# Attention and feed-forward block on one Trainium2 core: batch 0's loads, masks and conditioning reordered, and the output projection made from a rounded part and a remainder

## The chip, the cores and the metric

The kernel runs on one core of one Trainium2 chip. The metric is the device time of one execution in microseconds, as the median of several runs. Beside it there is one execution under the hardware profiler, whose span and rows are what the text below reads.

## The reference

Four batches (B = 4) of 512 tokens (S) with 256 features (D), 16 heads of 16. Cut to what is computed:

```python
x = rotate(x, theta, phi)                      # groups of four features turned by two angles
emb = silu(sin_emb(timestep)) @ W_ada + b_ada
scale, shift = split(emb[:, None, :], 2)
x = ln(x) * (1.0 + scale) + shift
q = heads(x @ Wq + bq); k = heads(x @ Wk + bk); v = heads(x @ Wv + bv)
scores = q @ k^T / 4 + attention_bias          # bias: (4, 16, 512, 512) float32, 64 MB
scores = where(src_mask, -inf, scores)         # mask: (4, 1, 512, 512), one byte each
ctx = softmax(scores) @ v
x = x + (ctx @ Wo + bo)
h = ln(x) * g2 + beta2
x = x + (gelu2(h @ W1 + b1) @ W2 + b2)         # W1 256x1024, W2 1024x256
```

## The kernel before, in words

The program is written engine by engine, with semaphores between them; each engine's order is the order of its code. A batch of attention has 64 units (`UNITS`). Unit u is one head with one quarter of the queries (128 queries by 512 keys): block `u // 8` is a group of four heads with half of the queries, and within it come head `u % 8 // 2` and query tile `u % 2`. Four units share one load of bias (`LOADS` = 16 loads a batch, each issued as two DMAs of 512 KB into a ring of `RING` = 5 slots).

What a unit needs, by engine:

- **SP** issues all DMAs: the bias loads (`load_bias`, line 481), for batch b + 1 also the store of its q and k parts to DRAM (`store_parts`, line 443) and their way back in stacked form (`stack`, line 412). A DMA that has to wait holds up all that stands behind it on SP.
- **TensorE (PE)**: step u of `batch` issues the q.k product of unit u + 2 (line 1021, bank_s, three banks), where `on_pe` says so also the product that adds the mask (line 1026), then the four transpositions of the probabilities of unit u - 2 (line 1036, bank_t), and every eighth step the product of probabilities and V (line 1048) and the turning back of a finished block (line 1055). A bank_s is free again when VectorE has read it.
- **POOL** adds the mask to the bias of two units at a time (line 558, `ring`), where `on_pe` doesn't give it to TensorE, and has work between loads by tables of load numbers: Newton steps of the root (`low_means`), scaling and shifting X (`scale_x`, `shift_x`), `add_bo` (line 576: b_o onto X), rests of the projected q and k.
- **VectorE (DVE)**: `sum_max` (line 1370) adds product and bias, writes scores and the negative row maximum (`row_low`); `copy_probs` (line 1380) moves three of eight transposed tiles to SBUF.
- **ScalarE (ACT)**: the exponential (line 803) three units behind, and the other five of eight tiles (line 812).

Beside this, in steps given by tables at the top, the engines prepare the next batch: `turn_rows` (`TURN_AT`: X transposed into bank_m, `round_xT` and `split_xT` make a rounded part and a rest in fp32r), four projections of q and k (`SIDE_AT`), two of V (`V_AT`, `values`, line 962). fp32r is the format in which TensorE multiplies float32 words rounded to fewer bits; a product of two parts each is made as the three products in `PAIRS` = (high, high), (high, low), (low, high). Before the change w_q, w_k, w_v, w_1 and w_2 are split so, and w_o isn't: the output projection is a plain float32 product of `ctxT` and `w_o`.

The output projection of the batch before comes in two halves of 256 tokens, at `OUT_AT` = 5 and 14:

```python
if u == at and not first:
    back_turn(b - 1, i)        # PE, L1068: ctx_tok transposed into bank_m
if u == at + 2 and not first:
    project_out(b - 1, i)      # PE, L1077: four products into bank_m
```

ScalarE's `copy_back` (line 823) copies bank_m to `ctxT` in between, and five units after `OUT_AT` VectorE's `residual` (line 1405) adds bank_m to X, then `residual_stats`. Bank_m has one user at a time: the side products and turn_rows use it too.

For the last batch there is no next one: `back_turn` and `project_out` of batch 3 stand at the end of the attention and in the first blocks of the feed-forward. There `feed` runs over 8 blocks of hidden features (line 1142 into four banks, gelu on ScalarE, `gT_parts` split by ScalarE and VectorE, line 1158 into the output banks); `first_hT` and `split_hT` (lines 1465 to 1477) prepare its input.

Ahead of the attention the kernel loads x, makes the embedding, rotates, normalises and projects batch 0; the masks of all batches are read as bytes into the space of `probs` (`load_mask`) and turned by ScalarE into what is added (`masks`, line 742): batch 0 to 2 before unit 0, batch 3 after unit 7 (`MASKS_AT`). During batch 0, ScalarE takes the roots for batches 2 and 3 (`deviations`, at `ROOT_AT`) and normalises rows of batches 1 to 3 (`hat`).

## Time and profile before

| | |
|---|---|
| median of 3 runs | 447.05 us (446.62 to 447.76) |
| the profiled execution: its own time, its span | 446.23 us, 444.4 us |
| mean granted clock of TensorE | 0.999 of full speed |
| busy share of PE, DVE, ACT, POOL | 95%, 78%, 79%, 65% |
| moved by DMA | 102.56 MB, mean 231 GB/s |
| instructions | 9860 |

The span is what the profile shows between first and last instruction; the 1.8 us beside it lie around it. In the page's slices of a fortieth of the span (11.1 us) TensorE is at nine tenths or more from the seventh on, except in the tenth (eight tenths) and the last. The first batch runs from about 34 us (after the preparation) to about 112, the others to about 344, and the feed-forward takes the rest. Matmuls overlap in the rows, since their ends are modelled: how long one holds TensorE is read from start to start.

### The profile page before, as it was taken

How to read it: one execution, taken by the hardware profiler on the slowest of the kernel's cores; microseconds unless marked ns; L12 is line 12 of the kernel's file. 1: busy time of each engine (PE TensorE's matmuls, PEld its weight loads, DVE VectorE, ACT ScalarE, POOL GpSimd, SP SyncE). 2: the span in 40 equal slices, each digit the busy share in tenths (PEclk: the TensorE clock that was granted, in tenths of full speed). 3: DMA queues.
4: the chain of work that ended last, by engine and by line, in shares of the span. 5: the costliest groups of instructions: out<-in, count | busy, mean ns of one | idle time of the engine just before them, and what ended most of it. 6: DMA issues, size and time to landing. Idle time of an engine off the chain costs nothing.

```text
span 444.4 us, 9860 instructions
## 1 busy us (share of the span) xinstructions
PE 422.2 (95%) x3292; PEld 319.8 (72%) x3292; DVE 345.4 (78%) x956; ACT 351.6 (79%) x612; POOL 287.8 (65%) x189
## 2 busy tenths in 40 slices
PE   7777789998999999999999999999999999999997
PEld 5554557775777777777777777776777878878885
DVE  6889599886988988988897898889897683636352
ACT  3689878998987999998898998989998483618170
POOL 0299398999989479985998797579993710020000
PEclk9999999999999999999999999999999999999999
DMA  6979999999999599999989999998913001010101
GB/s 211 328 232 306 353 320 369 290 371 321 344 305 286 172 311 326 275 367 280 251 290 313 339 293 360 315 307 272 375 48 108 1 0 47 1 48 0 48 1 47
DMA packets 71462, 102.56 MB, mean 231 GB/s; under 512 B 4726, under 2 KB 38006, under 8 KB 71414
## 3 DMA queue, kind: packets, MB, share of 16 engines
q1 hardware_dynamic: 71410, 101.96, 73.0%
q8 instruction: 26, 0.43, 0.4%
q14 instruction: 22, 0.18, 0.1%
...
## 4 chain that ended last, share of the span: by engine, by line
PE 68%; DVE 9%; DMA 7%; ACT 5%; issue 4%; SPq 3%; POOL 3%; ACTq 0%; DVEq 0%
PE bank_t L1036 18%; PE bank_c L1048 11%; PE bank_s L1021 9%; PE bank_t L1142 6%; DMA ring<-in_fside_Bx16xSxS 5%; PE bank_m L952 4%; POOL ring L558 3%; PE bank_c L1158 3%; PE bank_m L1158 3%; PE bank_m L1077 2%; PE bank_m L962 2%; PE bank_s L1142 2%; PE bank_s L1026 2%; DMA term_rows<-parts 2%; ACT scores L803 2%
## 5 line engine op out<-in xcount | busy, mean ns | idle before, releaser
L558 POOL TENSOR_TENSOR ring<-ring,mask_add 128x1024 f32<-128x1024 f32 x94 | 198.8, 2145 | 28.0 <-DMA ring<-in_fside_Bx16xSxS 28.0
L1370 DVE CUSTOM_DVE_ANT_0 scores<-bank_s,ring 128x512 f32<-128x512 f32 x256 | 170.5, 685 | 35.6 <-PE bank_s L1021 20.4
L803 ACT ACTIVATE scores<-scores,row_low 128x512 f32<-128x512 f32 x256 | 178.0, 725 | 15.2 <-DVE row_low L1370 14.7
L1036 PE MATMUL bank_t<-cst,scores 128*128 128x128 f32 x1024 | 154.1, 273 | 5.1 <-ACT probs L812 4.3
L1036 PEld LDWEIGHTS bank_t<-cst,scores 128*128 128x128 f32 x1024 | 126.3, 141 | 38.5 <-ACT scores L803 9.3
L1021 PE MATMUL bank_s<-stack_k,stack_q 96*128 96x512 bf16 x256 | 98.1, 383 | 5.0 <-DVE row_low L1370 2.8
L812 ACT ACTIVATE probs<-bank_t 128x512 f32<-128x512 f32 x160 | 94.8, 593 | 5.9 <-PE bank_t L1036 5.4
L1380 DVE COPY probs<-bank_t 128x512 f32<-128x512 f32 x96 | 65.9, 686 | 0.6 <-PE bank_t L1036 0.6
L1048 PE MATMUL bank_c<-probs,V 128*32 128x256 f32 x1024 | 61.9, 382 | 0.4 <-issue 0.4
L888 ACT ACTIVATE g_now<-bank_t,b_col 128x512 f32<-128x512 f32 x24 | 16.5, 689 | 37.4 <-PE bank_t L1142 35.5
L1048 PEld LDWEIGHTS bank_c<-probs,V 128*32 128x32 f32 x1024 | 30.2, 109 | 22.1 <-issue 5.8
L1021 PEld LDWEIGHTS bank_s<-stack_k,stack_q 96*128 96x128 bf16 x256 | 24.9, 97 | 24.0 <-DVE row_low L1370 15.3
L1493 DVE TENSOR_TENSOR gT_parts<-g_now,gT_parts 128x512 fp32r<-128x512 f32 x32 | 23.7, 757 | 22.2 <-ACT gT_parts L879 22.1
L704 POOL TENSOR_TENSOR X<-X,b_row 128x1024 f32<-128x1024 f32 x4 | 10.2, 2558 | 41.1 <-DVE V_next L1352 33.7
L1142 PE MATMUL bank_t<-hT_parts,w_parts 128*128 128x512 f32 x144 | 34.8, 393 | 0.0
L1142 PEld LDWEIGHTS bank_t<-hT_parts,w_parts 128*128 128x128 f32 x144 | 26.7, 188 | 5.5
L1026 PE MATMUL bank_s<-mask_add,ident_half 128*128 128x512 bf16 x68 | 25.8, 380 | 0.0
L1158 PE MATMUL bank_c<-w_parts,gT_parts 128*128 128x512 f32 x64 | 23.8, 408 | 1.3 <-DVE o_sb L1488 1.3
L1158 PE MATMUL bank_m<-w_parts,gT_parts 128*128 128x512 f32 x64 | 22.8, 395 | 0.0
L450 POOL TENSOR_TENSOR parts<-qk_rest,parts 128x512 bf16<-128x512 f32 x12 | 13.9, 1161 | 13.2 <-ACT parts L774 13.2
L1370 DVE DVE_READ_ACCUMULATOR2_ANT row_low<- 128x1 f32 x256 | 21.3, 83 | 0.0
L879 ACT ACTIVATE gT_parts<-g_now 128x512 fp32r<-128x512 f32 x32 | 19.5, 623 | 0.0
...
## 6 DMA issues: line engine op xcount, KB each, us to landing
ring<-in_fside_Bx16xSxS SPq DMA_DIRECT2D x128, 512.0 KB, 7.2
...
probs<-in_x SPq DMA_DIRECT2D x4, 512.0 KB, 8.0
...
```

The costliest lines, as they stand in the source:

```text
L558: pool.tensor_tensor(src, src, mask_add[:, bass.ds(b * NT + q, 2), :], ALU.add).then_inc(masked, 1)
L803: act.activation(scores[:, u % NSC, :], scores[:, u % NSC, :], ACT.Exp, scale=-1.0, bias=row_low[:, u % NSC:u % NSC + 1]).then_inc(exped, 1)
L812: act.activation(probs_of(u), t_bank(b, u)[:, :].rearrange("p (k q) -> p k q", k=NT), ACT.Copy)\
L1021: mm = pe.matmul(s_bank(b, u)[:, :], stack_q[:, g % 2, j, P * q:P * q + P], stack_k[:, g % 2, j, :], start=True, stop=not on_pe(b, u))
L1026: mm = pe.matmul(s_bank(b, u)[:, :], ident_half[:, :], mask, start=False, stop=True)
L1036: mm = pe.transpose(t_bank(b, u)[:, P * k:P * k + P], scores[:, u % NSC, P * k:P * k + P], ident)
L1048: mm = pe.matmul(bank_ctx[VW * j:VW * j + VW, :], V[:, k, 4 * (blk // 2) + j, :], probs[:, blk % 2, j, k, :], start=(k == 0), stop=(k == N ...
L1142: mm = pe.matmul(ff_bank(f)[:, :], w1_parts[:, i, c, P * f:P * f + P], hT_parts[:, j, c, :], start=(c == 0 and n == 0), stop=(c == NC - 1 ...
L1158: pe.matmul(bank[:, :], gT_parts[:, 0, f, P * t:P * t + P], w2_parts[:, f, :, :].rearrange("p i d -> p (i d)"), start=(f == 0), stop=False)
L1370: dve.tensor_tensor_reduce(out=scores[:, u % NSC, :], in0=s_bank(b, u)[:, :], in1=ring[:, slot_of(b, c), u % 4 // 2, u % 2, :], scale=-1.0 ...
L1380: dve.tensor_copy(probs_of(u), t_bank(b, u)[:, :].rearrange("p (k q) -> p k q", k=NT)).then_inc(copied_dve, 1)
L1493: dve.tensor_tensor(gT_parts[:, 1, f, :], g_now[:, f % 4, :], gT_parts[:, 0, f, :], ALU.subtract)\
```

## The change

It has two halves.

**The output projection.** `w_o` is loaded raw into the space of `w_ada_sb`, rounded by ScalarE at unit 44 of batch 0 into `w_o_parts[0]`, and POOL makes the remainder at load 13 (`w_o_parts[1]`). `copy_back` now writes the rounded part of the turned context, `ctxT_parts[0]`, and a new function of VectorE, `back_rest`, subtracts it from bank_m into `ctxT_parts[1]`, one unit after `OUT_AT`. `project_out` makes twelve fp32r products of 128x256, three for each of the four before, and waits for `back_rest`. It comes three steps after `back_turn`, not two, the residual six units after it, not five; the second half goes from step 14 to 15. `ctxT_parts` holds one half, not both, so `copy_back` waits for the projection of the half before. In the tail `back_rest` of the first half stands behind `split_hT`, and the second half's `project_out` goes from block 2 of the feed-forward to block 3.

**Batch 0 and the tables.** Only the masks of batches 0 and 1 are loaded ahead. Those of 2 and 3 are loaded on SP after the stack of the second group, into the space of `qk_rest` (`NFULL` 3 to 2), and converted at units 17 and 21. The bias loads 4 and 5 are issued ahead of the store of the parts (4 right after 3, 5 after the masks); the wait for the stores behind it is gone, and one for the embedding stands before `w_o`. `add_bo` runs once in each batch at load 7, where it ran for batches 0 and 1 at load 8 of batch 0. The roots and Newton steps of batches 2 and 3 are one call each. In batch 0 `on_pe` gives TensorE two more loads' share of masks, j = 3 in blocks 2 and 3 (four units). `TURN_AT`, `SIDE_AT`, `V_AT` and `HAT2_AT` move by one or two units.

```diff
-HAT_AT, MASKS_AT = [2, 3, 4, 5], 7
+HAT_AT, MASKS_AT = [2, 3, 4, 5], [17, 21]
...
-ROOT_AT, STEP_AT, SCALES_AT = [15, 30], [4, 12], 2
+ROOT_AT, STEP_AT, SCALES_AT = 28, 8, 2
...
-TURN_AT = [[13, 17], [11, 20], [11, 20]]
-SIDE_AT = [23, 30, 38, 42]
+TURN_AT = [[13, 17], [12, 22], [12, 22]]
+SIDE_AT = [25, 32, 39, 43]
 SIDES = [0, 2, 1, 3]
-V_AT = [27, 34]
-NFULL = 3
+V_AT = [29, 36]
+NFULL = 2
 NV = NT // 2
 
...
-OUT_AT = [5, 14]
+OUT_AT = [5, 15]
+WO_HIGH_AT, WO_LOW_AT = 44, 13
...
-HIGH_AT, LOW_AT, V_BIAS_AT = 1, 2, 2
+HIGH_AT, V_BIAS_AT = [2, 1, 1], 2
...
-RESIDUAL_AT = 5
+LOW_BACK_AT, PROJECT_AT, RESIDUAL_AT = 1, 3, 6
...
-HAT2_AT, SCALE2_AT, SHIFT2_AT, ROW_AT = [32, 33, 36, 37], 11, 12, 8
+HAT2_AT, SCALE2_AT, SHIFT2_AT, ROW_AT = [34, 36, 37, 38], 11, 12, 7
...
-FIRST_ON_PE = 2
+FIRST_ON_PE, TWO_ON_PE = 2, [2, 3]
...
-        ctxT = sb("ctxT", [P, NC, S])
+        once = ExitStack()
+        w_ada_sb = sb("w_ada_sb", [P, NC, 2 * D], stack=once)
+        once.close()
+        ctxT_parts = sb("ctxT_parts", [P, 2, NC, HALF], F32R)
         cst = sb("cst", [P, C_ALL])
         w_qk_parts = sb("w_qk_parts", [P, 2, NC, 2 * D], F32R)
         w_v_parts = sb("w_v_parts", [P, 2, NC, D], F32R)
-        w_o = sb("w_o", [P, NC, D])
...
-        w_ada_sb = ctxT[:, :, :]
+        w_o_raw = w_ada_sb[:, :, 0:D]
...
-            return j == ON_PE and blk not in POOL_ALONE[b] or (b == 0 and blk < FIRST_ON_PE)
+            return j == ON_PE and blk not in POOL_ALONE[b] or b == 0 and (blk < FIRST_ON_PE or j == 3 and blk in TWO_ON_PE)
...
-            load_mask(1, B, 1)
+            load_mask(1, 2, 1)
...
             load_bias(0, 3, first=True)
+            load_bias(0, 4, first=True)
             stack(sp, 0, 1, first=True)
+            sp.wait_ge(rest2, NT)
+            sp.wait_ge(cast2, NT)
+            sp.dma_start(late_words.rearrange("p (t k) -> p t k", t=2 * NT),
+                         mask[2:B].rearrange("b o (t p) k -> p (b o t) k", p=P)).then_inc(mask_in[2], 16)
+            load_bias(0, 5)
             store_parts(sp, 0, 1)
-            load_bias(0, 4, first=True)
-            sp.dma_start(w_o[:, :, :], wo.rearrange("(c p) n -> p c n", p=P)).then_inc(rows_in, 16)
+            sp.wait_ge(emb_done, B)
+            sp.dma_start(w_o_raw, wo.rearrange("(c p) n -> p c n", p=P)).then_inc(rows_in, 16)
             sp.dma_start(bo_row[:, :], bo.rearrange("(o n) -> o n", o=1).broadcast_to([P, D])).then_inc(rows_in, 16)
             sp.dma_start(b1_col[:, :], b1).then_inc(rows_in, 16)
             sp.dma_start(g2_col[:, :], g2).then_inc(rows_in, 16)
             sp.dma_start(beta2_col[:, :], beta2).then_inc(rows_in, 16)
-            for i in range(2):
-                sp.wait_ge(stored[i], stored_before(1))
-
             def batch(b, last):
                 for c in range(RING, LOADS + RING):
+                    if b == 0 and c == RING:
+                        continue
...
+                    if b == 0 and c == WO_LOW_AT:
+                        pool.wait_ge(wo_high, 1)
+                        pool.tensor_tensor(w_o_parts[:, 1, :, :], w_o_raw, w_o_parts[:, 0, :, :], ALU.subtract).then_inc(wo_split, 1)
+                    if b == 0 and c == STEP_AT:
+                        low_means(2 * NT, TILES, 3)
...
-                    if not last and c == ROW_AT:
+                    if c == ROW_AT:
                         if b == 0:
                             pool.wait_ge(rows_in, 16 * 5)
-                            add_bo(0)
-                        add_bo(b + 1)
+                        add_bo(b)
                     for n, at in enumerate(SIDE_AT):
...
+                raw = early_raw[:, lo:hi, :] if hi <= 2 * NT else late_raw[:, lo - 2 * NT:hi - 2 * NT, :]
+                act.activation(mask_add[:, lo:hi, :], raw, ACT.Copy, scale=MASKED).then_inc(mask_done, 1)
...
-                act.wait_ge(wo_done, b * 2 + FREE_1)
-                act.activation(ctxT[:, :, HALF * i:HALF * i + HALF],
+                act.wait_ge(wo_done, b * 2 + i + FREE_1)
+                act.wait_ge(wo_split, 1)
+                act.activation(ctxT_parts[:, 0, :, :],
                                bank_m[:, :].rearrange("p (c n) -> p c n", c=NC), ACT.Copy).then_inc(back_out, 1)
 
...
-                    if first and u == MASKS_AT:
-                        masks(1, 3 * NT, TILES)
-                    if first and u in ROOT_AT:
-                        of = 2 + ROOT_AT.index(u)
-                        deviations(NT * of, NT * of + NT, of + 1)
+                    if first and u in MASKS_AT:
+                        lo = 2 * NT + NT * MASKS_AT.index(u)
+                        masks(2, lo, lo + NT)
+                    if first and u == WO_HIGH_AT:
+                        act.wait_ge(rows_in, 16 * 5)
+                        act.activation(w_o_parts[:, 0, :, :], w_o_raw, ACT.Copy).then_inc(wo_high, 1)
+                    if first and u == ROOT_AT:
+                        deviations(2 * NT, TILES, 3)
                     if first and u in HAT_AT:
                         hat(NT + HAT_AT.index(u))
...
-                pe.wait_ge(back_out, b * 2 + i + 1)
+                pe.wait_ge(back_low, b * 2 + i + 1)
                 for q in range(2):
                     for c in range(NC):
-                        at = P * (2 * i + q)
-                        mm = pe.matmul(bank_m[:, D * q:D * q + D], ctxT[:, c, at:at + P], w_o[:, c, :],
-                                       start=(c == 0), stop=(c == NC - 1))
+                        for n, m in PAIRS:
+                            mm = pe.matmul(bank_m[:, D * q:D * q + D], ctxT_parts[:, m, c, P * q:P * q + P], w_o_parts[:, n, c, :],
+                                           start=(c == 0 and (n, m) == PAIRS[0]), stop=(c == NC - 1 and (n, m) == PAIRS[-1]))
                 mm.then_inc(wo_done, 1)
 
...
-                        if u == at + 2 and not first:
+                        if u == at + PROJECT_AT and not first:
...
-                    if first and f == 2:
+                    if first and f == 3:
...
+                if s == NT:
+                    dve.wait_ge(mask_done, B)
...
+            def back_rest(b, i):
+                dve.wait_ge(back_out, b * 2 + i + 1)
+                dve.tensor_tensor(ctxT_parts[:, 1, :, :], bank_m[:, :].rearrange("p (c n) -> p c n", c=NC), ctxT_parts[:, 0, :, :],
+                                  ALU.subtract).then_inc(back_low, 1)
+
...
+                        if u == at + LOW_BACK_AT and not first:
+                            back_rest(b - 1, i)
                         if u == at + RESIDUAL_AT and not first:
                             residual(b - 1, i)
...
             split_hT(0, first=True)
+            back_rest(B - 1, 0)
             denominator(B - 1, HALVES - 1)
             divide(B - 1, HALVES - 1)
-            for i in range(2):
-                residual(B - 1, i)
-                residual_stats(B - 1, i)
+            residual(B - 1, 0)
+            residual_stats(B - 1, 0)
+            back_rest(B - 1, 1)
+            residual(B - 1, 1)
+            residual_stats(B - 1, 1)
             normalise(1)
```

How the rows lie now, at the places that are spoken of below. **TensorE, batch 1, steps 5 to 8**: L1021 is the q.k product, L1036 the transposed probabilities, `bank_m<-w_o,ctxT` the projection. Before:

```order
L1068 MATMUL bank_m<-cst,ctx_tok 128x128 x4
L1021 MATMUL bank_s0<-stack_k,stack_q 128x512
L1036 MATMUL bank_t2<-cst,scores 128x128 x4
L1021 MATMUL bank_s1<-stack_k,stack_q 128x512
L1036 MATMUL bank_t0<-cst,scores 128x128 x4
L1077 MATMUL bank_m<-w_o,ctxT 128x256 x4
L1021 MATMUL bank_s2<-stack_k,stack_q 128x512
L1026 MATMUL bank_s2<-mask_add,ident_half 128x512
L1036 MATMUL bank_t1<-cst,scores 128x128 x4
```

And with the change (L1039, L1054, L1095 in their place):

```order
L1086 MATMUL bank_m<-cst,ctx_tok 128x128 x4
L1039 MATMUL bank_s0<-stack_k,stack_q 128x512
L1054 MATMUL bank_t2<-cst,scores 128x128 x4
L1039 MATMUL bank_s1<-stack_k,stack_q 128x512
L1054 MATMUL bank_t0<-cst,scores 128x128 x4
L1039 MATMUL bank_s2<-stack_k,stack_q 128x512
L1044 MATMUL bank_s2<-mask_add,ident_half 128x512
L1054 MATMUL bank_t1<-cst,scores 128x128 x4
L1073 MATMUL bank_c<-cst,ctx_raw 128x128 x2
L1095 MATMUL bank_m<-w_o_parts,ctxT_parts 128x256 x12
```

The projection stands one step later, behind the turned block (L1073), as one row of twelve products for one of four.

**VectorE, batch 1, units 6 to 8**: ISA at L1370 (then L1390) is `sum_max` of units 6, 7 and 8 with its reading of the row maximum, in brackets are the semaphores waited for. Before:

```order
L1370 ISA scores,row_low<-bank_s1,ring 128x512 [waits turned,masked,qk_done]
L1370 ISA row_low 128x1
L1370 ISA scores,row_low<-bank_s2,ring 128x512 [waits turned,masked,qk_done]
L1370 ISA row_low 128x1
L1370 ISA scores,row_low<-bank_s0,ring 128x512 [waits turned,masked,qk_done]
```

And with the change:

```order
L1390 ISA scores,row_low<-bank_s1,ring 128x512 [waits turned,masked,qk_done]
L1390 ISA row_low 128x1
L1422 TENSOR_TENSOR ctxT_parts<-bank_m,ctxT_parts 128x512 [waits back_out]
L1390 ISA scores,row_low<-bank_s2,ring 128x512 [waits turned,masked,qk_done]
L1390 ISA row_low 128x1
L1390 ISA scores,row_low<-bank_s0,ring 128x512 [waits turned,masked,qk_done]
```

`ctxT_parts<-bank_m,ctxT_parts` is `back_rest`; it waits for ScalarE's `copy_back` and stands in front of the sum of unit 7.

**SP, batch 0**, from the fourth load on. Before (`term_rows<-parts` is the last of the six stores, L481 a bias load in two DMAs):

```order
L481 DMA ring<-in_fside_Bx16xSxS_0 128x2x512 x2
L412 DMA stack_q<-term_rows 96x4x512
...
L443 DMA term_rows<-parts 128x512
L481 DMA ring<-in_fside_Bx16xSxS_0 128x2x512 x2
L498 DMA w_o<-in_L1_cond_Wo 128x2x256
...
L481 DMA ring<-in_fside_Bx16xSxS_0 128x2x512 x6
```

And with the change (L489 is the bias load, L507 the late masks):

```order
L489 DMA ring<-in_fside_Bx16xSxS_0 128x2x512 x4
L420 DMA stack_q<-term_rows 96x4x512
L420 DMA stack_k<-term_rows 96x4x512
L507 DMA qk_rest<-in_mask_Bx1xSxS_bk0 128x8x128
L489 DMA ring<-in_fside_Bx16xSxS_0 128x2x512 x2
...
L451 DMA term_rows<-parts 128x512
L512 DMA w_ada_sb<-in_L1_cond_Wo 128x2x256
...
L489 DMA ring<-in_fside_Bx16xSxS_0 128x2x512 x4
```

Two bias loads (four DMAs) stand ahead of the stack where one stood, then come the masks and a third load, and only then the stores.

## Rows read from the trace of the kernel before

**Rows 1.** The page, part 1: busy time and share of the span by engine
```profile
PE 422.2 (95%) x3292; PEld 319.8 (72%) x3292; DVE 345.4 (78%) x956; ACT 351.6 (79%) x612; POOL 287.8 (65%) x189
```

**Rows 2.** Windows: length, busy us of PE, PEld, DVE, ACT, POOL, PEclk, DMA, GB/s
```profile
37.15:49.98 12.83, 9.10 (x56) 5.46 (x54) 10.58 (x32) 12.83 (x21) 9.47 (x8) 1.00 1.05 330
49.98:61.00 11.02, 9.12 (x82) 6.13 (x82) 6.38 (x17) 7.88 (x16) 6.19 (x10) 1.00 1.02 357
61.00:100.00 39.00, 39.00 (x345) 29.14 (x345) 35.00 (x101) 36.72 (x68) 36.78 (x25) 1.00 1.07 335
100.00:112.00 12.00, 10.36 (x89) 6.80 (x88) 8.42 (x28) 9.94 (x18) 12.00 (x8) 1.00 1.05 321
112.00:180.00 68.00, 67.92 (x605) 51.26 (x604) 59.83 (x169) 61.92 (x112) 58.11 (x29) 1.00 0.90 290
```

**Rows 3.** Timeline, PE, batch 1, steps 5 to 8: start, us, engine, line
```profile
122.63 0.60 PE L1068 MATMUL bank_m<-cst,ctx_tok 128*128 128x128 f32 x4
...
123.94 0.60 PE L1036 MATMUL bank_t<-cst,scores 128*128 128x128 f32 x4
124.38 1.89 PE L1077 MATMUL bank_m<-w_o,ctxT 128*128 128x256 f32 x8
126.11 0.38 PE L1021 MATMUL bank_s<-stack_k,stack_q 96*128 96x512 bf16 x1
126.33 0.38 PE L1026 MATMUL bank_s<-mask_add,ident_half 128*128 128x512 bf16 x1
```

**Rows 4.** Timeline, PE, batch 1: before and after one V projection
```profile
159.02 0.60 PE L1036 MATMUL bank_t<-cst,scores 128*128 128x128 f32 x4
...
160.92 0.39 PE L1021 MATMUL bank_s<-stack_k,stack_q 96*128 96x512 bf16 x1
```

**Rows 5.** Timeline, DVE, ACT, batch 1, units 5 to 7; tile xT_low
```profile
122.39 0.69 DVE L1370 CUSTOM_DVE_ANT_0 scores<-bank_s,ring 128x512 f32<-128x512 f32 x1 [0.55 <-PE bank_s L1021]
...
123.27 0.60 ACT L823 ACTIVATE ctxT<-bank_m 128x512 f32<-128x512 f32 x1 [1.16 <-PE bank_m L1068]
...
L1298 DVE TENSOR_TENSOR xT_low<-bank_m,xT_high x7: 678/684/686, 17.6 to 221.6; 128x512 fp32r<-128x512 f32 x7
```

**Rows 6.** Timeline, ACT, batch 1, second copy_back
```profile
135.44 0.60 ACT L823 ACTIVATE ctxT<-bank_m 128x512 f32<-128x512 f32 x1
```

**Rows 7.** Timeline, DVE, then the chain that ended last, in the tail
```profile
342.03 1.29 DVE L1477 TENSOR_TENSOR hT_parts<-hT,hT_parts 128x512 fp32r<-128x512 f32 x2
...
342.82 1.93 PE bank_m L1077 x8
...
346.92 1.39 PE bank_t L1142 x6
...
366.13 0.49 PE bank_c L1158
```

**Rows 8.** Timeline, ACT, batch 0, after unit 7
```profile
43.63 1.90 ACT L742 ACTIVATE mask_add<-probs 128x2048 bf16<-128x2048 uint8 x1
```

**Rows 9.** Batch 0: chain, SP's timeline, DMA issued at 53.8, PE's timeline
```profile
46.99 7.16 DMA ring<-in_fside_Bx16xSxS
...
52.52 3.97 SPq L481 DMA_DIRECT2D ring<-in_fside_Bx16xSxS  x6
...
ring<-in_fside_Bx16xSxS SPq DMA_DIRECT2D x1, 512.0 KB, 7.2
...
67.96 0.38 PE L1021 MATMUL bank_s<-stack_k,stack_q 96*128 96x512 bf16 x1
```

**Rows 10.** POOL's timeline in batch 0; one line of the groups view
```profile
70.53 2.15 POOL L558 TENSOR_TENSOR ring<-ring,mask_add 128x1024 f32<-128x1024 f32 x1 [1.64 <-DMA ring<-in_fside_Bx16xSxS]
72.65 4.74 POOL L576 TENSOR_TENSOR X<-X,bo_row 128x1024 f32<-128x1024 f32 x2
...
105.41 14.75 POOL L558 TENSOR_TENSOR ring<-ring,mask_add 128x1024 f32<-128x1024 f32 x7
...
L711 POOL TENSOR_TENSOR w_parts<-w_raw,w_parts 128x512 fp32r<-128x512 f32 x4 | 5.0, 1307 | 0.0
```

44 lines of the change are left out of this document (22 added, 22 removed).

## The prediction

> **What bounds the kernel now.** I read the page first for the busiest engine: TensorE is busy 95% of the span [rows 1]. A share that high can hide stages with other limits, so I cut the time up into windows next [rows 2]. The reader is to see three things there. From 61 to 100 and from 112 to 180 us TensorE is busy in all but 0.1 us: in this steady part time is TensorE's work, and any wait that is put in front of it is time lost. In batch 0 it isn't: it is idle 3.7 us between 37.15 and 49.98 (ScalarE is busy the whole 12.8 us), 1.9 us up to 61, and 1.6 us from 100 to 112, where POOL is busy all 12 us. Third, the DMA engines are at a share above 1 in all three stretches of batch 0. So the change's first half works where there are some 7.3 us to win, and its second half (the projection) works where there is nothing idle to hide in.
>
> **The projection's price on TensorE.** In the timeline one half of a projection, four float32 products in eight records, holds TensorE from 124.38 to 126.11, 1.73 us [rows 3]. The changed one has twelve products of 128x256 in reduced form, which is what one V projection has today. It lies between two other steps: a transposition holds TensorE for 0.44 us (123.94 to the projection at 124.38 [rows 3]), so it runs from 159.02 + 0.44 to 160.92, 1.46 us [rows 4]. So a half gives back **0.27 us**, eight of them 2.2 us.
> The Trainium skill ("FP8 and Floating Point Precision", TensorE Precision Notes) has true float32 make four passes, which would leave three quarters of 1.73, 1.30 us, and make the eight halves give 3.4 us in place of 2.2. The trace doesn't bear that out for this shape: the V block shows 0.12 us a product.
>
> **The wait it adds, first half (steps 5 to 8 of a batch).** Before, back_turn at step 5 starts at 122.63 and ScalarE copies the bank at 123.27 [rows 3, 5]; the projection starts at 124.38 without a wait. Now VectorE must make the rest after that copy. Its price is that of the same form, xT_low from bank_m, 684 ns alone [rows 5], and some 0.61 from start to start in a full queue, as two of the kind last 1.29 together [rows 7]. VectorE's order puts it at u = 6, ahead of the sum of unit 7. That sum runs at 122.39 today, before the copy has even begun [rows 5]; behind the rest it can start only at 123.27 + 0.60 + 0.04 + 0.61 = 124.52, and its row_low is out at 125.2. TensorE needs it for the q.k product of unit 10, the first thing of step 8, and with the projection gone from step 7 step 8 comes at 124.38. It stands 0.87 us. Less the 0.27 this costs **0.6 us**, in batches 1, 2 and 3: 1.8.
>
> **Second half (steps 15 to 18).** ScalarE is late here: its copy_back starts at 135.44, after copy_ctx [rows 6]. In the new order exp(15) comes in between, so I put the copy at about 136.4 (pushed on also by the first wait), the rest at 137.0 to 137.65, the sum of unit 17 out at 138.3. Step 18 would be there at 137.7 in the same shifted time, so TensorE stands some 0.7, less 0.27: 0.45 in batches 1 and 2. Batch 3 has no next batch to prepare, VectorE and ScalarE are freer, and steps 16 and 17 about cover the chain: a gain of 0.1. Between 0.27 given back (all covered) and 1.1 lost (ScalarE one more unit late) both ends stay open. Steady part: 1.8 + 0.9 - 0.1 = **+2.6 us**.
>
> **The tail.** TensorE's first projection of batch 3 starts at 342.82 [rows 7]. The rest is queued behind split_hT, whose two instructions hold VectorE from 342.03 to about 343.25 [rows 7]; it is ready at 343.97. TensorE waits 1.15 and gets 0.27 back: 0.9 late. Then project_out(3, 1) moves behind one more block of the feed-forward, 1.39 us as the one at 346.92 [rows 7]. The critical chain runs from this projection through the residual in VectorE's queue to TensorE's third output block at 366.13 [rows 7], so its delay isn't absorbed: 0.9 + 1.4 - 0.27 = **+2.0 us**.
>
> **Batch 0, what goes.** Mask conversion at u = 7 takes ScalarE 1.9 us from 43.63 on, in the stretch that ScalarE sets [rows 8]; it goes, and so does another before unit 0. The latter wins nothing: ScalarE then waits for POOL's low_mean anyway. The bias of load 4 is issued at 46.99, after six stores, and takes 7.16 us to land [rows 9]; POOL's mask add and units 16 to 19 wait for it, about the 1.9 idle us of the second window. Issued straight after load 3, it lands by some 48, and these go too. Up to here 1.9 + 1.9 and a bit: 4 us by unit 20.
> **What takes it back.** The queue. DMA is full [rows 2], so a transfer lands when what was issued ahead of it is through. Load 6 (units 24 to 27) is issued at about 53.8, in the middle of the six transfers from 52.52, and lands 7.2 us on, at 60.9 [rows 9]. In the new order the same transfers stand ahead of it, and 0.5 MB of masks more: at 330 GB/s [rows 2] 1.6 us. It lands at 62.5, is masked by POOL (2.15) at 64.7, and unit 24's sum is out at 65.4. TensorE stands ready for step 25 at 62.6 (67.96 today [rows 9], less the side projection that it has by then behind it, 1.4, less the 4 won) and waits 2.8 us. A gain of 1.2 us is left of the 4. Late masks at u = 17 and 21 (1.9 each) fall into this wait and cost nothing; without it they would be seen. Four mask products more on TensorE (0.22 each, the distance of the q.k product and its mask product [rows 3]) cost 0.44, as two fall into the wait.
> POOL: load 8 lands at 70.53 today, plus 1.6: masked at 74.2 [rows 10]. From there to the add of load 14 its queue takes 34.9 us (72.68 to 107.54); it loses both bo adds (4.7) and gets the rest of w_o (1.31) [rows 10]: it is there at 105.7, 1.8 us earlier. Of the 1.6 us idle in the last window most goes. Batch 0 is then held to what POOL wins: **-1.7 us**. Bounds: nothing, if more is queued than I count; 6.4 (7.3 less four products, 0.9) if no queue holds it.
>
> **Small edits.** The rounding of w_o (ScalarE, u = 44, some 0.6) is done 20 us before its first use; should that cover go, 0.6 is seen once. add_bo one per batch: the one that falls into batch 3 takes 2.4 on a POOL that waits for DMA there. NFULL = 2, the side and V steps one to two units later: same work, and SP's store waits at most 0.5 us on POOL. Nothing for these, 0.5 at worst.
>
> **Sum.** +2.6 + 2.0 - 1.7 = +2.9, against the profiled execution's own 446.23: 449.1. That execution lies 0.8 under the median of 447.05, on which the sum gives 449.9. I take the middle, **449.5 us**. About 0.3% (1.3 us) is what a measurement of this kernel can tell from no change.
>
> **Rivals.**
> 1. *The queue in batch 0 delivers in time* (faster). Place: load 6 at unit 24, and POOL at load 14. If load 6 lands before 58.5 and load 14 is masked before 104, TensorE keeps its lead and batch 0 gives 6.4 instead of 1.7: 449.5 - 4.7 = **444.8**. For it: POOL loses a good 9 us of work in batch 0 (two adds of 2.15 and one of bo, and the rest spread better), loads 4 and 5 are out 8 us earlier. Against it: DMA share above 1 throughout [rows 2]. Chance 0.18.
> 2. *It delivers in part*: unit 24 is on time, POOL still sets the end of the batch. 3.3 instead of 1.7: **447.9**, no difference. 0.18.
> 3. *The rest is hidden* (faster): TensorE doesn't stand at steps 8 and 18, because VectorE's lead or a longer step covers the chain. Each of six halves then gives 0.27, and in the tail only the moved block is seen: 4.2 and 1.1 less, **444.2**. The point is whether back_low comes before 124.4 in today's time; the rows give 124.5 and the sum still behind it. 0.09.
> 4. *Batch 0 doesn't do what it is laid out for*: the masks' 0.5 MB and ScalarE's two conversions eat all of it. 449.5 + 1.7 = **451.2**. 0.10.
> My forecast has 0.45; its own range is 448.4 to 451.0.
>
> **How the numbers follow.** Faster: rivals 1 and 3, 0.27. Same: rival 2 and the low edge of the forecast, 0.22. Slower: 0.51. The range takes in rivals 1, 2 and 4 and the bound of the second halves (0.65 more in two batches): 444.5 to 452.0; outside are most of rival 3 and the ends of the terms.
>
> **What would show it.** The new half projection at 1.46 us. In batches 1 to 3 TensorE idle about 0.9 us ahead of the q.k product of unit 10, put down to row_low, and VectorE idle ahead of ctxT_parts until ScalarE's copy. In the tail 1.1 us idle ahead of the first projection, and the gT_parts rests starting 2 us later after it. In batch 0 ScalarE ahead by 1.9 at unit 8, no wait at unit 16, POOL waiting for DMA at load 6 and TensorE for row_low at step 25. It is wrong if that last wait is missing, or if TensorE's busy time from 112 to 336 stays as full as today.

## The result, and the profile after

The changed kernel takes **452.86 us** (median of 5 runs, 448.94 to 453.94) where the kernel before takes 447.05 (446.12 to 447.76): a ratio of 1.0108, with a 95% interval of 1.0063 to 1.0153. It is slower, as forecast; the forecast was 449.5, and 452.86 lies 0.9 us above the upper end of the range. A second series of 6 runs gave 451.68 (448.98 to 452.76), ratio 1.009 (1.0063 to 1.0117). The profiled execution of the first series is its fastest, 448.94 us with a span of 447.2; the sum of the prediction gave 449.1 for an execution of the kind profiled before (446.23). What the other executions lose beside it is looked for below, in batch 0. The kernel before spreads too: 18 executions of it lay between 444.99 and 449.14 us. Part 1 of the page of after, to be read against [rows 1]:

```profile
PE 423.3 (95%) x3328; PEld 320.9 (72%) x3328; DVE 349.4 (78%) x964; ACT 352.6 (79%) x611; POOL 283.5 (63%) x181
```

TensorE is busy 1.1 us more in a span 2.8 us longer. What the 1.1 us are, the row doesn't say, since the ends of matmuls are modelled; the rest of the 2.8 is waiting. Where the time goes shows in the start of `sum_max` of the first unit of a batch on VectorE (its 65th, 129th, ... row of that kind in the timeline). The second execution of the changed kernel is the traced one of the second series (451.88 us):

| stretch | before | after | after, second trace | difference |
|---|---|---|---|---|
| up to batch 1 | 115.17 | 112.56 | 115.57 | -2.61 / +0.40 |
| batch 1 | 76.99 | 78.49 | 78.50 | +1.50 / +1.51 |
| batch 2 | 76.95 | 78.50 | 78.49 | +1.55 / +1.54 |
| batch 3 to its last unit | 67.58 | 67.90 | 67.91 | +0.32 / +0.33 |
| from there to the end | 107.71 | 109.75 | 109.63 | +2.04 / +1.92 |
| span | 444.4 | 447.2 | 450.1 | +2.8 / +5.7 |

All but the first line are the same in both traces to 0.12 us: the steady part and the tail cost 5.4, and batch 0 gives back 2.6 in the one and loses 0.4 in the other. The one trace of the kernel before (446.23 us) is itself 0.8 to 1.0 us under its medians. By medians of the second series batch 0 gives back 0.9 (an estimate: 451.68 - 447.24 - 5.3).

**The steady part.** TensorE's timeline of batch 1, steps 7 to 9, then 16 to 18 (start, length, engine, line, in brackets the idle time ahead and what ended it):

```profile
121.33 0.60 PE L1054 MATMUL bank_t<-cst,scores 128*128 128x128 f32 x4
122.64 0.39 PE L1039 MATMUL bank_s<-stack_k,stack_q 96*128 96x512 bf16 x1 [0.71 <-DVE row_low L1390]
...
123.65 1.66 PE L1095 MATMUL bank_m<-w_o_parts,ctxT_parts 128*128 128x256 f32 x12
125.15 0.39 PE L1039 MATMUL bank_s<-stack_k,stack_q 96*128 96x512 bf16 x1
...
134.75 0.60 PE L1054 MATMUL bank_t<-cst,scores 128*128 128x128 f32 x4
135.95 0.39 PE L1039 MATMUL bank_s<-stack_k,stack_q 96*128 96x512 bf16 x1 [0.60 <-DVE row_low L1390]
...
136.54 1.66 PE L1095 MATMUL bank_m<-w_o_parts,ctxT_parts 128*128 128x256 f32 x12
138.04 0.39 PE L1039 MATMUL bank_s<-stack_k,stack_q 96*128 96x512 bf16 x1
```

To be read against [rows 3, 4]. The q.k product of step 8 has to wait for `row_low`: its start is 122.64 where the transposition at 121.33 with its 0.44 is over at 121.77, 0.87 us. At step 18 it is 134.75 + 0.44 to 135.95, 0.76 us. Batch 2 has the same two waits (idle 0.71 and 0.59 us in the rows), batch 3 has 0.71 and 0.17. The projection now holds TensorE 1.50 us (123.65 to 125.15). VectorE at the first of the two places:

```profile
121.28 0.69 DVE L1422 TENSOR_TENSOR ctxT_parts<-bank_m,ctxT_parts 128x512 fp32r<-128x512 f32 x1 [2.06 <-ACT ctxT_parts L838]
121.89 0.68 DVE L1390 CUSTOM_DVE_ANT_0 scores<-bank_s,ring 128x512 f32<-128x512 f32 x1
122.49 0.08 DVE L1390 DVE_READ_ACCUMULATOR2_ANT row_low<- 128x1 f32 x1
```

VectorE stands idle for 2.06 us in front of the rest (L1422), until ScalarE's copy is done, and the sum that TensorE needs starts behind it at 121.89 and has its maximum out after 122.49.

**The tail**, TensorE and then VectorE, against [rows 7]:

```profile
344.73 1.68 PE L1095 MATMUL bank_m<-w_o_parts,ctxT_parts 128*128 128x256 f32 x12 [1.16 <-DVE ctxT_parts L1422]
...
348.34 3.00 PE L1160 MATMUL bank_t<-hT_parts,w_parts 128*128 128x512 f32 x12
351.18 1.58 PE L1095 MATMUL bank_m<-w_o_parts,ctxT_parts 128*128 128x256 f32 x12
```

```profile
342.79 1.28 DVE L1504 TENSOR_TENSOR hT_parts<-hT,hT_parts 128x512 fp32r<-128x512 f32 x2
343.99 0.68 DVE L1422 TENSOR_TENSOR ctxT_parts<-bank_m,ctxT_parts 128x512 fp32r<-128x512 f32 x1
...
352.80 0.69 DVE L1430 TENSOR_TENSOR X<-bank_m,X 128x512 f32<-128x512 f32 x1 [2.86 <-PE bank_m L1095]
```

The rest (L1422) waits behind the last instruction of `split_hT` until 343.99, TensorE idles 1.16 us ahead of the projection, and the last half's projection comes at 351.18, behind the blocks that begin at 348.34; its residual is at 352.80.

**Batch 0.** POOL's mask adds of loads 4 to 7, in the first trace:

```profile
46.93 2.13 POOL L571 TENSOR_TENSOR ring<-ring,mask_add 128x1024 f32<-128x1024 f32 x1
53.42 2.14 POOL L571 TENSOR_TENSOR ring<-ring,mask_add 128x1024 f32<-128x1024 f32 x1 [4.36 <-DMA ring<-in_fside_Bx16xSxS]
61.21 2.13 POOL L571 TENSOR_TENSOR ring<-ring,mask_add 128x1024 f32<-128x1024 f32 x1 [5.65 <-DMA ring<-in_fside_Bx16xSxS]
64.42 2.15 POOL L571 TENSOR_TENSOR ring<-ring,mask_add 128x1024 f32<-128x1024 f32 x1 [1.08 <-DMA ring<-in_fside_Bx16xSxS]
```

and of loads 5 and 6 in the second trace:

```profile
53.54 2.14 POOL L571 TENSOR_TENSOR ring<-ring,mask_add 128x1024 f32<-128x1024 f32 x1 [4.60 <-DMA ring<-in_fside_Bx16xSxS]
64.02 2.12 POOL L571 TENSOR_TENSOR ring<-ring,mask_add 128x1024 f32<-128x1024 f32 x1 [8.34 <-DMA ring<-in_fside_Bx16xSxS]
```

Load 4 is masked at 46.93, where POOL waited until 54.22 before, and unit 16 starts 4.4 us earlier (52.12 for 56.48). Load 6 comes at 61.21 in the one and at 64.02 in the other: unit 24 is then 1.4 us ahead of before, or 1.4 behind. In windows around it, first trace, then second (columns as in [rows 2]):

```profile
60.00:64.00 4.00, 3.62 (x38) 2.18 (x26) 1.79 (x5) 4.00 (x6) 2.13 (x1) 1.00 1.04 377
64.00:68.00 4.00, 3.90 (x25) 3.11 (x26) 4.00 (x13) 3.58 (x7) 3.58 (x2) 1.00 1.11 262
68.00:72.00 4.00, 3.71 (x45) 2.35 (x44) 3.97 (x16) 3.55 (x8) 1.60 (x2) 1.00 1.07 351
```

```profile
60.00:64.00 4.00, 3.47 (x34) 2.18 (x27) 1.14 (x4) 4.00 (x7) 0.00 (x0) 1.00 0.99 355
64.00:68.00 4.00, 1.79 (x9) 1.01 (x10) 1.73 (x4) 1.71 (x4) 2.85 (x2) 0.89 1.10 293
68.00:72.00 4.00, 4.00 (x19) 3.18 (x18) 3.97 (x17) 3.03 (x6) 3.75 (x2) 0.68 1.09 247
```

In the second TensorE works 1.79 of the 4 us from 64 on (the wait is for row_low, 2.2 us in one piece), and **behind the wait the granted clock is lower**: 0.89 and then 0.68 in the mean of 4 us, part of the time at the lower of its two levels (1.2 GHz). From unit 24 to 32 it takes 11.94 us there (66.28 to 78.22) and 11.20 in the first trace (63.48 to 74.68). So 2.8 us of late load became 3.5 by unit 32, of which 3.0 are left when batch 1 begins. I put the 0.7 down to the clock. Three more traces have the same batch 0 (runs 5, 6 and 12, whose edits begin behind it): two at full clock take 11.21 and 11.21 us for these eight units, the one with a clock of 0.57 takes 12.15.

The wait for row_low is the one that the prediction had put at step 25, at 2.8 us. TensorE at that step, first trace, then second:

```profile
64.57 0.38 PE L1073 MATMUL bank_c<-cst,ctx_raw 128*128 128x128 f32 x2
64.78 0.38 PE L1039 MATMUL bank_s<-stack_k,stack_q 96*128 96x512 bf16 x1
```

```profile
64.44 0.38 PE L1073 MATMUL bank_c<-cst,ctx_raw 128*128 128x128 f32 x2
67.03 0.55 PE L1039 MATMUL bank_s<-stack_k,stack_q 96*128 96x512 bf16 x1 [2.21 <-DVE row_low L1390]
```

In the first trace it isn't there. What stands ahead of it, in both traces, are two waits for ScalarE (`probs`, L826), 1.31 us at 58.41 and 0.48 at 64.10 in the first.

The five traces with this batch 0 don't fall into two kinds. In order of the start of load 6's mask add:

| trace | SP issues load 6 | mask add starts | batch 1 starts |
|---|---|---|---|
| first | 56.61 | 61.21 | 112.56 |
| run 5 | 56.54 | 61.79 | 113.93 |
| run 6 | 57.12 | 62.59 | 114.16 |
| second | 57.04 | 64.02 | 115.57 |
| run 12 | 57.18 | 64.43 | 116.94 |

The later load 6, the later batch 1, over 4.4 us. So one trace of a changed batch 0 against another shows nothing of a microsecond or two at its end; the medians have to carry that. SP's timeline in the first trace shows the way of load 6 (the fourth row):

```profile
42.23 5.46 SPq L489 DMA_DIRECT2D ring<-in_fside_Bx16xSxS  x2
47.79 4.62 SPq L451 DMA_DIRECT2D term_rows<-parts  x6
52.45 0.51 SPq L512 DMA_DIRECT2D w_ada_sb<-in_L_cond_Wo  x1
...
56.61 2.02 SPq L489 DMA_DIRECT2D ring<-in_fside_Bx16xSxS  x4
```

It is issued at 56.61, not at the 53.8 that I had used from before: SP stands 4.09 us in the issue of load 5's first DMA (at 42.23). It then needs 4.6 us from the issue to the mask add in the first trace and 7.0 in the second, not the 8.7 forecast, and the queue isn't full all that time: from 58 to 60 us the DMA share is 0.84 and 0.58 in these two traces.

### The profile page after: what moved, and what is told of

Same layout as the page of the kernel before. It is cut to its first block, busy times and chain, and to the rows that moved or that the text cites. A ratio compares the mean times of both kernels' runs of the same rounds, so it can differ in the third digit from the quotient of the medians.

```text
span 447.2 us, 9934 instructions
## 1 busy us (share of the span) xinstructions
PE 423.3 (95%) x3328; PEld 320.9 (72%) x3328; DVE 349.4 (78%) x964; ACT 352.6 (79%) x611; POOL 283.5 (63%) x181
## 4 chain that ended last, share of the span: by engine, by line
PE 66%; ACT 12%; DVE 11%; issue 7%; POOL 4%; DMA 0%; DVEq 0%; ACTq 0%; SPq 0%; POOLq 0%
PE bank_t L1054 18%; PE bank_c L1066 12%; PE bank_s L1039 9%; PE bank_t L1160 6%; ACT scores L817 4%; PE bank_m L970 3%; ACT probs L826 3%; PE bank_c L1176 3%; PE bank_m L1176 2%; PE bank_m L1095 2%; POOL V L597 2%; PE bank_m L980 2%; PE bank_s L1160 2%; PE bank_s L1044 2%; DVE scores L1390 1%
## 5 line engine op out<-in xcount | busy, mean ns | idle before, releaser
L571 POOL TENSOR_TENSOR ring<-ring,mask_add 128x1024 f32<-128x1024 f32 x92 | 194.9, 2149 | 30.5 <-DMA ring<-in_fside_Bx16xSxS 30.5
L1390 DVE CUSTOM_DVE_ANT_0 scores<-bank_s,ring 128x512 f32<-128x512 f32 x256 | 169.4, 683 | 18.6 <-PE bank_s L1039 10.6
L1054 PE MATMUL bank_t<-cst,scores 128*128 128x128 f32 x1024 | 153.9, 273 | 6.5 <-ACT probs L826 5.5
L1054 PEld LDWEIGHTS bank_t<-cst,scores 128*128 128x128 f32 x1024 | 126.7, 141 | 39.3 <-ACT scores L817 10.9
L1039 PE MATMUL bank_s<-stack_k,stack_q 96*128 96x512 bf16 x256 | 98.3, 384 | 3.8 <-DVE row_low L1390 3.5
L826 ACT ACTIVATE probs<-bank_t 128x512 f32<-128x512 f32 x160 | 94.4, 590 | 5.1 <-PE bank_t L1054 4.6
L1039 PEld LDWEIGHTS bank_s<-stack_k,stack_q 96*128 96x128 bf16 x256 | 24.9, 97 | 22.6 <-DVE row_low L1390 14.2
L1044 PE MATMUL bank_s<-mask_add,ident_half 128*128 128x512 bf16 x72 | 27.4, 380 | 0.0
L1390 DVE DVE_READ_ACCUMULATOR2_ANT row_low<- 128x1 f32 x256 | 21.2, 83 | 0.0
```

The costliest lines, as they stand in the source:

```text
L571: pool.tensor_tensor(src, src, mask_add[:, bass.ds(b * NT + q, 2), :], ALU.add).then_inc(masked, 1)
L826: act.activation(probs_of(u), t_bank(b, u)[:, :].rearrange("p (k q) -> p k q", k=NT), ACT.Copy)\
L1039: mm = pe.matmul(s_bank(b, u)[:, :], stack_q[:, g % 2, j, P * q:P * q + P], stack_k[:, g % 2, j, :], start=True, stop=not on_pe(b, u))
L1044: mm = pe.matmul(s_bank(b, u)[:, :], ident_half[:, :], mask, start=False, stop=True)
L1054: mm = pe.transpose(t_bank(b, u)[:, P * k:P * k + P], scores[:, u % NSC, P * k:P * k + P], ident)
L1390: dve.tensor_tensor_reduce(out=scores[:, u % NSC, :], in0=s_bank(b, u)[:, :], in1=ring[:, slot_of(b, c), u % 4 // 2, u % 2, :], scale=-1.0 ...
```

## The experiments

Twelve runs. Their medians, with the kernel before run beside them on the same chip (447.24, 447.22, 447.04 and 446.54 in the four series):

| run | median us (n) | ratio to before (95%) |
|---|---|---|
| after_again | 451.68 (6) | 1.0090 (1.0063 to 1.0117) |
| old_projection | 447.46 (12) | 1.0009 (0.9984 to 1.0033) |
| new_projection | 453.39 (5) | 1.0142 (1.0118 to 1.0165) |
| rest_later | 448.91 (7) | 1.0053 (1.0028 to 1.0077) |
| load6_first | 452.06 (6) | 1.0111 (1.0068 to 1.0154) |
| tail_f2 | 450.56 (10) | 1.0070 (1.0044 to 1.0095) |
| old_tables | 445.11 (10) | 0.9960 (0.9931 to 0.9989) |
| best1 | 447.67 (12) | 1.0003 (0.9970 to 1.0037) |
| old_tables_pool | 445.09 (12) | 0.9960 (0.9934 to 0.9987) |
| rest_later_f2 | 448.51 (12) | 1.0028 (1.0007 to 1.0048) |
| masks_later | 449.80 (9) | 1.0070 (1.0044 to 1.0096) |
| old_tables_masks | 445.66 (12) | 0.9988 (0.9971 to 1.0006) |

**1. The changed kernel again.** No edit.

> The changed kernel as it is, once more. Its five times so far are 448.94 and four between 452.3 and 453.9, and only the execution of 448.94 left a trace; the kernel before lies within 1.6 us. Theory A (the losses are fixed waits, the spread is chance of that chip): all runs near 449 to 450. Theory B (the changed kernel has a second course of events, some 4 us longer, that it takes in most executions): again most runs at 452 to 454, and a trace of one of them shows in one stretch 4 us that the trace at 448.94 hasn't. Where, decides between batch 0 (DMA queue) and the tail.

Nearer to theory B: of eleven executions two are at 449 and nine between 451.5 and 453.9, and the trace of one of the nine (451.88) puts the whole difference between units 23 and 32 of batch 0, as shown above. A second course of events it isn't, though: the five traces above lie spread between the two.

**2. Only batch 0's half of the change** (the diff is cut to two places, and lines are joined).

```diff
-    pe.wait_ge(back_low, b * 2 + i + 1)
+    pe.wait_ge(back_out, b * 2 + i + 1)
...
-OUT_AT = [5, 15]; LOW_BACK_AT, PROJECT_AT, RESIDUAL_AT = 1, 3, 6
+OUT_AT = [5, 15]; PROJECT_AT, RESIDUAL_AT = 2, 5
```

> The changed kernel with the plain float32 projection back (two steps after back_turn, no rest on VectorE or POOL, no rounding of w_o, second half at step 15, last half in the tail before block 2 again); loads, masks and conditioning stay as changed. If the projection's price is what I summed (+3.4 steady by the trace, +2.0 in the tail), it comes 5 us under the changed kernel: 444 us by its profiled execution, and TensorE doesn't wait for row_low ahead of the q.k product of unit 10 in batches 1 to 3. Rival (batch 0's reordering is what costs, above all in the longer executions): 447 to 453, as wide a spread as the changed kernel.

447.46: 4.2 us under the changed kernel, not 5, and no better than the kernel before. The waits for row_low at steps 8 and 18 (the products of units 10 and 20) are gone. Batches 1 and 2 take 77.62 and 77.60 us, which is still 0.6 more than before: that isn't the work of the new projection (see 4). The spread stays with batch 0's half: 445.85 to 450.52 here, 452.76 to 455.01 in run 3.

**3. Only the projection's half**, put into the kernel before.

> The kernel before with only the projection's half of the change (parts of w_o and of the context, the tables of turns, sides, V and hats that go with it; NFULL = 2, since the split w_o takes the 2 KB); loads, masks, bo and conditioning of batch 0 as before. Sum of my terms: +3.4 and +2.0: 451.5 to 452 us, with the same 0.87 us in front of unit 10's q.k product. If it comes at 449 or below, part of the wait is made by batch 0's changes; if it spreads over 4 us, the spread is the projection's.

453.39 us, 6.2 over the kernel before. By stretches: up to batch 1 +1.52, then +1.52, +1.54, +0.56, and +2.06 from the last unit on. The steady part and the tail are those of the changed kernel. New is the first: here POOL still has its old load in batch 0, where it sets the end of the batch [rows 2], and the remainder of w_o stands in its queue. POOL, then TensorE behind it:

```profile
104.58 1.28 POOL L674 TENSOR_TENSOR w_o_parts<-w_ada_sb,w_o_parts 128x512 fp32r<-128x512 f32 x1
```

```profile
109.96 0.39 PE L1036 MATMUL bank_s<-stack_k,stack_q 96*128 96x512 bf16 x1 [2.25 <-DVE row_low L1385]
```

TensorE waits 2.25 us for row_low there; the kernel before waits 1.04 at the same place. The 1.28 us that I had counted as POOL's in passing are seen almost in full when its two bo adds aren't taken away. This rests on one trace of each, and the new tables stand in the run's batch 0 as well, so it is argued and not shown.

**4. The tables.** To run 2 the old steps are given back (lines joined):

```diff
-TURN_AT = [[13, 17], [12, 22], [12, 22]]; SIDE_AT = [25, 32, 39, 43]; V_AT = [29, 36]; OUT_AT = [5, 15]
+TURN_AT = [[13, 17], [11, 20], [11, 20]]; SIDE_AT = [23, 30, 38, 42]; V_AT = [27, 34]; OUT_AT = [5, 14]
```

> The run with the old projection, with the tables of turns, sides, V and of the output projection's start also put back (TURN_AT 11 and 20, SIDE_AT 23, 30, 38, 42, V_AT 27 and 34, OUT_AT 5 and 14). There a batch took 77.62 us against 76.99 before, and no rest was made. Theory (the moved steps cost some 0.6 us a batch by themselves): 76.9 to 77.1 us for batches 1 and 2. Rival (it is the masks, bo and conditioning that moved, or only lost records): still 77.6.

Batches 1 and 2 take 76.99 us each, and the median is 445.11: **faster than the kernel before** by 0.4% (0.9931 to 0.9989). So batch 0's half is worth 2.1 us, once it is free of the tables. The tables cost 0.62 us in each of two batches, and batch 0 itself ends 1.4 us earlier with the old ones (113.81 for 115.25), though load 6's mask add starts at the same time in both (63.52 and 63.61); the medians, 2.35 us apart, leave about 1.1 for it. I count them as the projection's price all the same: bank_m has one user at a time, and a chain that is one step longer pushes turn_rows and all that follows it. The new projection wasn't run with the old tables.

**5. The rest one unit later.**

```diff
-LOW_BACK_AT, PROJECT_AT, RESIDUAL_AT = 1, 3, 6
+LOW_BACK_AT, PROJECT_AT, RESIDUAL_AT = 2, 3, 6
```

> The changed kernel with back_rest one unit later on VectorE, behind the sum of unit 7 and of unit 17 (LOW_BACK_AT 2); TensorE's projection stays at the end of steps 8 and 18. Theory (the sum queued behind the rest is what TensorE waits for): the waits of 0.87 and 0.76 us go, none of the same size comes, since the rest is there 1.2 us before the projection; each of six halves gains, 3 to 4.5 us in all: 445 to 446 us for a profiled execution like the 448.94. Rival (VectorE has no room there, the next sum is late by as much): within 1 us of the changed kernel.

448.91, 2.8 us under the changed kernel, of which the traces show 2.3 in batches 1 to 3: the sum that was queued behind the rest is what TensorE waited for. The remainder lies within batch 0's spread. The waits for row_low are gone; in their place stand smaller ones for ScalarE (TensorE's timeline, batch 1):

```profile
123.86 0.63 PE L1054 MATMUL bank_t<-cst,scores 128*128 128x128 f32 x4 [0.34 <-ACT probs L826]
...
124.47 1.66 PE L1095 MATMUL bank_m<-w_o_parts,ctxT_parts 128*128 128x256 f32 x12
...
136.76 0.63 PE L1054 MATMUL bank_t<-cst,scores 128*128 128x128 f32 x4 [0.23 <-ACT probs L826]
```

Batches 1 and 2 take 77.73 and 77.72 us, 0.1 more than with the old projection and the same tables, and batch 3 takes 67.14. That is 0.44 less than before, but 0.15 of it is there with the old projection and these tables too (67.43): the two halves give back 0.15 each, not the 0.27 that I had.

**6. The last half's projection ahead of block 2.**

```diff
-                    if first and f == 3:
+                    if first and f == 2:
```

> The changed kernel with the last half's projection ahead of block 2 of the feed-forward again, in place of block 3. The rest for it is there at 349.94 in the changed kernel's trace, block 1 ends at about 349.8: next to no wait. Theory (VectorE's queue behind the second residual sets TensorE's output blocks): 1.2 to 1.4 us less than the changed kernel in the stretch from unit 255 to the end. Rival (the blocks of the feed-forward cover it): no difference there.

From unit 255 to the end it takes 108.62 us (447.7 - 339.08), 1.0 to 1.1 less than the changed kernel; the medians are 1.1 apart (450.56 and 451.68). Somewhat less than the 1.4 of the block.

**7. Load 6 ahead of the small loads.**

```diff
             store_parts(sp, 0, 1)
+            load_bias(0, 6)
             sp.wait_ge(emb_done, B)
...
-                    if b == 0 and c == RING:
+                    if b == 0 and c <= RING + 1:
```

> The changed kernel with the bias load 6 (units 24 to 27) issued right behind the six stores, ahead of w_o, bo and the three small columns, which stood in front of it. In the changed kernel's traces it is issued at 56.6 and 57.0 and masked by POOL at 61.2 and 64.0, while the DMA engines fall to 64 GB/s at 59.5: they run dry while SP issues small loads. Theory (its issue is late, the queue isn't full): it is issued at about 53, masked by 59 to 60.5, TensorE no longer waits 3 to 5 us at unit 24, granted clock stays full there; batch 0 gains 2 to 4 us against the changed kernel's usual execution: median 448 to 449.5, spread below 2.5 us. Rival (what I wrote in the prediction: it waits for the 0.5 MB of masks and the stores ahead of it in a full queue): it lands within 1 us of before, median 451 to 452.

My theory fell. Issued at 54.35, some 2.5 us earlier, load 6 is masked from 62.72 on, 1.3 us earlier than in the second trace of the changed kernel (64.02) and inside the 61.21 to 64.43 of the five traces, not 3.5 to 5 us earlier; load 7 comes 0.6 later than in the second trace, and later than in all five (64.42 to 67.42). POOL's adds of loads 6 and 7:

```profile
62.72 2.13 POOL L572 TENSOR_TENSOR ring<-ring,mask_add 128x1024 f32<-128x1024 f32 x1 [5.78 <-DMA ring<-in_fside_Bx16xSxS]
67.92 2.14 POOL L572 TENSOR_TENSOR ring<-ring,mask_add 128x1024 f32<-128x1024 f32 x1 [3.07 <-DMA ring<-in_fside_Bx16xSxS]
```

Batch 0 ends at 115.66 for 115.57, the median is 452.06: the rival, the queue of the prediction. What is won at load 6 is given up at load 7, and the sum is unchanged.

**8. The late masks behind load 6**, converted at units 25 and 27, not 17 and 21. Beside run 7:

```diff
-MASKS_AT = [17, 21]
+MASKS_AT = [25, 27]
...
             load_bias(0, 6)
+            sp.dma_start(late_words..., mask[2:B]...).then_inc(mask_in[2], 16)
```

The masks' DMA and the two waits of SP ahead of it leave their place in front of load 5.

> The changed kernel with the late masks' 0.5 MB issued behind the stores and load 6, not ahead of load 5, and converted at units 25 and 27. Against the run with load 6 first (452.1; POOL's mask add of load 5 at 54.8, of load 6 at 62.7, of load 7 at 67.9) it moves nothing but these 0.5 MB. Theory (the DMA queue sets batch 0, whatever stands first lands first): load 5 about 1.5 us and load 6 1 to 1.5 us earlier, load 7 no earlier, TensorE waits at unit 28 in place of 24, batch 0's end within 1 us of 115.6: 451 to 452.5. Rival (the masks are what makes TensorE wait): batch 0 ends at 113 or before, 449 to 450.

Loads 6 and 7:

```profile
59.71 2.15 POOL L570 TENSOR_TENSOR ring<-ring,mask_add 128x1024 f32<-128x1024 f32 x1 [4.51 <-DMA ring<-in_fside_Bx16xSxS]
65.64 2.13 POOL L570 TENSOR_TENSOR ring<-ring,mask_add 128x1024 f32<-128x1024 f32 x1 [3.78 <-DMA ring<-in_fside_Bx16xSxS]
```

Both come some 3.0 and 2.3 us earlier than in run 7, batch 0 ends at 114.39, and the median is 449.80, 2.3 us under run 7. The rival was nearer. Load 6, at 59.71, is outside the five traces' range; the end of batch 0 isn't, and rests on the medians. The run moves two things, the 0.5 MB in the queue and ScalarE's two conversions; in the changed kernel TensorE waits 1.3 us for ScalarE's copy at 58.41, behind the conversion at unit 17, and here that wait is missing. I haven't parted the two.

**9. The same on the best version.** Run 4 with load 6 and the masks moved as in run 8, conversions at units 24 and 25.

> The run with old projection and old tables (445.1 us), with load 6 and then the late masks issued behind the stores, converted at units 24 and 25. In the changed kernel this moved the end of batch 0 from 115.57 to 114.39 and the median from 451.7 to 449.8. If batch 0's queue gives that with the old tables too: 443.3 to 444.3, faster than the kernel before by 0.6 to 0.8%. Rival (here the next batch's first projection at step 23 has its rest at unit 26, which waits for the masks' conversion at unit 25; VectorE stands and the gain is lost): 445 or more.

445.66, no gain over run 4: the rival, and it can be seen. The first rest of batch 1's projections waits for the conversions, and VectorE stands in front of it (VectorE's timeline):

```profile
64.74 0.69 DVE L1389 COPY probs<-bank_t 128x512 f32<-128x512 f32 x1
68.72 0.75 DVE L1314 SCALAR_TENSOR_TENSOR qk_rest<-bank_m,b_qk,parts 128x512 f32<-128x512 f32 x1 [3.29 <-issue]
```

3.29 us idle. Behind it the granted clock is 0.67 in the window from 68 to 72 us.

**10. POOL gets its masks back**, in run 4: `TWO_ON_PE = []`.

> The run with old projection and old tables (445.1 us), with TensorE's extra mask products of batch 0 given back to POOL (TWO_ON_PE empty): four products of 0.22 us less on TensorE, two adds of 2.15 us more on POOL. In the traces POOL stands idle 7.85 us ahead of load 6 and some 2.3 us ahead of load 8, so the add for units 22 and 23 is free. Theory (TensorE sets batch 0 from unit 28 on, POOL has room): 0.4 to 0.9 us less, 444.3 to 444.7. Rival (POOL is the bound, as it was in the kernel before from 100 to 112 us): its queue of the last loads comes 2 us later, TensorE waits there, 445 to 447.

445.09 for 445.11: no difference, neither the 0.4 to 0.9 gained nor the 2 lost. Four products on TensorE and two adds on POOL are worth the same here as far as these medians tell, or both little. Its trace is no help: TensorE waits 2.43 us there for a stack at 54.18, at which run 4 doesn't stand.

**11. and 12. The sums.** Run 5 with load 6 first and the tail changed (projection ahead of block 2, ScalarE's copy ahead of its table load, the rest ahead of `split_hT`), and run 5 with the edit of run 6 alone:

> The changed kernel with all that the traces speak for: rest one unit later, load 6 ahead of the small loads, and in the tail the projection before block 2, ScalarE's copy_back ahead of its table load and the rest ahead of split_hT. If the terms add up: changed kernel (449 to 452) less 2.8 (rest_later), less 2 to 3 (load 6), less 2 to 2.5 (tail): 442.5 to 445, faster than the kernel before (447.2). Rival (what is won in one stretch is waited off in the next): 446 or more.

> The changed kernel with the rest one unit later (448.9) and the last half's projection ahead of block 2 (1.1 to 1.5 us less by itself). If they add: 447.4 to 447.8, the kernel before (447.2) within the measurement. In the run that combined these two with load 6 and another order in the tail, one rest of hT took 2.88 us on VectorE while POOL's 2.58 us add ran, and TensorE waited 1.61 us for it; here the order of the tail is the changed kernel's, so all rests of hT should take 0.68 and the stretch from unit 255 to the end 108.3 to 108.7 us. Rival: they don't add, 448.5 or more.

447.67 and 448.51: the first is level with the kernel before, both miss what was expected of them. In run 12 the tail takes 108.58 us, as expected; the rest of the difference is batch 0, which the run doesn't edit: its traced execution waits for load 6 and then has a mean clock of 0.57 from 68 to 72 us. In run 11 the tail takes 109.14, more than with the one edit alone, and the reason was a surprise (last section).

## Why the prediction was right, and where it wasn't

- **The steady part**, +2.6: measured +3.4. The waits are as worked out: 0.87 us forecast and 0.87 measured ahead of unit 10's product, 0.7 and 0.76 at the second half. Run 5 shows the cause: with the rest behind the sum they go. Against run 2, which has the same tables, the projection costs 0.87, 0.90 and 0.47 us in batches 1 to 3, where 1.05, 1.05 and 0.5 were forecast. The +3.4 is that and the tables.
- **The small edits**, "nothing for these, 0.5 at worst": this step failed. The moved tables cost 0.62 us in each of batches 1 and 2 and 1.1 to 1.4 in batch 0 (run 4). I had taken "same work, some units later" for free. What of the tables does it wasn't parted: the traces show waits for ScalarE of at most half a microsecond at several steps.
- **The tail**, +2.0: +2.04 and +1.92. TensorE's wait was 1.16 for 1.15. The moved block alone is worth 1.1 (run 6), not 1.4.
- **Batch 0**, -1.7: -2.6 in one traced execution, +0.4 in the other, about -0.9 by the second series' medians. The outline held: load 6 comes late and takes back what was won at unit 16, and runs 7 and 8 bear out that what stands ahead of it in the queue matters. I had it over with its mask add at 64.7, and it is at 63.34 and 66.14 in the two traces (61.21 and 64.02 and an add of 2.13). That the forecast lies between them is in part luck, as two errors cancelled: it was issued 3 us later than I had it and came through the queue faster. The conversions were to fall into the wait at step 25, and don't: TensorE waits 1.31 us for ScalarE behind the one at unit 17, before it is there. In the execution of the first trace this and 0.48 us more for ScalarE stand in place of the wait for load 6. By the prediction's own test, that it is wrong if that last wait is missing, its account of batch 0 fails in that trace; in the second, with 2.21 us for 2.8 forecast, it holds. And I hadn't counted what can follow a wait: some 0.7 us at a lower clock. POOL's add of load 14, forecast to be over at 105.7, is over at 104.93 and 107.72.
- **The projection on TensorE**, 1.46 a half: 1.50 at step 8. The Trainium skill ("FP8 and Floating Point Precision", TensorE Precision Notes) has float32 make four passes, by which three would be 1.30 (an estimate from that count and the 1.73); the rows give 1.50.
- **The rivals.** "Batch 0 doesn't do what it is laid out for" was priced at 451.2 and is nearest to both medians: with the new tables batch 0 gives little or nothing, and run 8, which moves the masks' 0.5 MB and the conversions, gets 2.3 us. Its chance was 0.10, and the forecast's 0.45. "The rest is hidden" is excluded by the two waits. "The queue delivers in time" wanted load 6 before 58.5, and no trace of the changed kernel has it masked from before 61.2.

So the sum met the execution traced, 449.1 against 448.94, by luck: that is the fastest of the five, and two errors cancelled, the steady part 0.8 dearer and batch 0 giving 0.9 more. For the medians it was 2.2 and 3.4 us short. In the second trace, 2.8 over the sum, 0.8 of it are the steady part (the tables) and 2.1 batch 0.

What stays open: why executions of the same batch 0 get load 6 up to 3 us apart. SP issues it within 0.6 us in all five traces, so most of the difference is in the landing.
